# Half units of the gate and up projections by token pairs, statistics shared with ACT, low parts of eight products on POOL

## Chip, cores and metric

One Trainium2 chip, one core used. The metric is device time of one execution in microseconds (us). A core has five engines with queues of their own, each run in order: PE (TensorE), DVE (VectorE), ACT (ScalarE), POOL (GpSimd) and SP, which here only issues DMAs. They meet through semaphores.

## What is computed

For `x` (16 batches x 128 tokens x 256 channels) and `ctx` of the same shape:

```python
x = x + tanh(g_xattn) * wkv(time_decay, time_first, layernorm(x), ctx)   # k = layernorm(x), v = ctx
x = x + tanh(g_ffn) * moe(layernorm(x), gate_weight, gate_up_proj, down_proj, layer_alpha)
```

`wkv` is a recurrence over the 128 tokens of a batch, channel by channel: two decayed sums (of exp(k) and of exp(k)*v) and their quotient. `moe` has 32 experts with 96 inner channels each. The 8 largest softmax probabilities of a token are kept, those under 0.05 dropped, the rest normalised; every expert computes `silu(x @ w_gate) * (x @ w_up) @ w_down`, weighted by the token's share.

## The kernel before

**Tiling.** The 16 batches go as 8 pairs (256 tokens) through the recurrence and the layernorms, and as 4 groups of 2 pairs (512 tokens) through the experts. The 32 x 96 inner channels are cut into 24 slices of 128, so there are 4 x 24 = 96 units, numbered n. A unit is: gate and up (`project`, L679: 6 matmuls of 512 columns each), silu on ACT (L287), the product with up on DVE (`dve_prod`, L505), the product with the routing weights on DVE (`dve_h`, L512), and down (L709: 6 matmuls). Matmuls run in fp16 with each operand split in a high and a low part, three products per pair of operands. So ACT makes the high part of the hidden product (`act_high`, L294) and DVE its low part (`dve_low`, L358), both before down. Likewise each of the 24 weight slices has a high part from ACT (L236) and a low part: the first six from POOL (L353), for which ACT also scales the staged slice (L238), the others from DVE (L498).

**A pair's chain.** Statistics of x on DVE (L396, L399, L405), the power -1/2 on POOL (L349), a shift on DVE (L415), normalising on ACT (L246), transposes on PE (`pe_keys`), exp on ACT, then on DVE the product with ctx (L427), the scan (L434), the sums (L439), the reciprocal (L446), the mix (L450) and the residual (L455). After it the second layernorm: `pe_natural` (L648), statistics and shift on DVE, power on POOL, normalising on ACT (L265), `pe_normalised` (L656), and xn2 split into high (ACT, L271) and low (DVE, L459).

**Order.** Each engine's program is written out by hand: a preamble with pairs 0 and 1 whole, then a loop over m from -6 to 95 in which gate and up of unit m+6 stand beside down of unit m. `pair_at` and `routed_at` say at which m the steps of pairs 2 to 7 and the routing of a group are put. Gate goes to a ring of 2 PSUM buffers, freed by the silu, up to a ring of 3, freed by `dve_prod`, and h_hi and h_lo to rings of 3, freed by down. Routing of group 0 (24 small matmuls, L666; DVE L467 to L493; transposes L676; ACT L281) stands at m = -6 to -3. POOL's weight slices 0 to 3 are held back by `sums_ready` until DVE starts its reciprocals. A weight load on SP's queue waits for the low part of the slice four before it.

Of the kernel before, what the change touches and what calls it, by code (L numbers as in the profile page):

```python
# [11 lines left out]
P = 128  # L12
# [17 lines left out]
POOL_LOW = 6  # L30
# [6 lines left out]

LEAD = 6
HRING = 7
# [21 lines left out]
def rwkv_moe_kernel(nc, x, xt, ctx, params, gate_wt, weights, out):  # L61
    with ExitStack() as st:
# [32 lines left out]
        nm1, nm2 = sb("nm1", [P, NP, PAIR, 1]), sb("nm2", [P, NP, PAIR, 1])  # L95

# [49 lines left out]
        var1_ready, rs1_ready, nm1_ready, xn1_ready = (sem(n + "1_ready") for n in ("var", "rs", "nm", "xn"))  # L146
        var2_ready, rs2_ready, nm2_ready, xn2_ready = (sem(n + "2_ready") for n in ("var", "rs", "nm", "xn"))
# [7 lines left out]
        hh_ready, hl_ready, down_done = sem("hh_ready"), sem("hl_ready"), sem("down_done")  # L155
        evac_ready, out_done = sem("evac_ready"), sem("out_done")
        dve_step = sem("dve_step")
# [5 lines left out]
        def pair_at(m, first, second):  # L163
            for p in range(PAIR, NP):
                if base(p // 2) + (second if p % 2 else first) == m:
                    return p
            return None

        def routed_at(m, off):
            at = m - off + LEAD  # L170
            return at // NJ if at % NJ == 0 and 0 <= at // NJ < NG else None

        def wait_low(eng, j):
            if j < POOL_LOW:
                eng.wait_ge(wl_pool, j + 1)
            else:
                eng.wait_ge(wl_dve, j - POOL_LOW + 1)
# [55 lines left out]
        def weight_high(act, j):  # L233
            act.wait_ge(w_loaded[j % WRING], 16 * (j // WRING + 1))
            stage = w_stage[:, j % WRING, :]
            last = nc.scalar.activation(w_hi[:, j, :], stage, ACT.Copy, scale=WSCALE)  # L236
            if j < POOL_LOW:
                last = nc.scalar.activation(stage, stage, ACT.Copy, scale=WSCALE)  # L238
            last.then_inc(wh_ready, 1)

# [42 lines left out]
        def act_silu(act, n):  # L283
            act.wait_ge(gate_done, n + 1)
            if n >= HRING:
                act.wait_ge(hl_ready, n - HRING + 1)
            nc.scalar.activation(hidden[:, n % HRING, :], ps_gate[:, n % 2, :], ACT.Silu,  # L287
                                 scale=GU_UNSCALE).then_inc(silu_ready, 1)
# [8 lines left out]
        def _(act):  # L297
            act.dma_start(par[:], params).then_inc(par_loaded, 16)
# [20 lines left out]
            weight_high(act, 4)  # L319
            act_norm2(act, 1)  # L320
            act_norm1(act, 2)
            act_x_high(act, 1)
            act_exp(act, 2)
            act_norm1(act, 3)
            weight_high(act, 5)
            for m in range(-LEAD, NU):
                if (g := routed_at(m, 0)) is not None:
                    act_route_exp(act, g)
                if (p := pair_at(m, 1, 8)) is not None and p > 2:
                    act_exp(act, p)  # L330
                if (g := routed_at(m, 3)) is not None:
                    act_comb(act, g)
                if m + LEAD < NU:
                    act_silu(act, m + LEAD)
                if 0 <= m + 1 < NU:
                    act_high(act, m + 1)
                if (p := pair_at(m, -1, 0)) is not None and p > 3:
                    act_norm1(act, p)
                if (p := pair_at(m, 12, 21)) is not None:
                    act_norm2(act, p)  # L340
                if (p := pair_at(m, 13, 22)) is not None:
                    act_x_high(act, p)
                if POOL_LOW <= m + 10 < NJ:
# [3 lines left out]
        def pool_rsqrt(pool, ve, rs, p, ready, done):  # L347
            pool.wait_ge(ready, p + 1)
            nc.gpsimd.tensor_tensor(rs[:, p], ve[:, p], halfpow[:].unsqueeze(2), ALU.pow).then_inc(done, 1)  # L349
# [5 lines left out]

        def dve_low(dve, n):
            dve.wait_ge(hh_ready, n + 1)
            nc.vector.tensor_tensor(h_lo[:, n % SRING, :], hidden[:, n % HRING, :], h_hi[:, n % SRING, :],  # L358
                                    ALU.subtract).then_inc(hl_ready, 1)

        @block.gpsimd
        def _(pool):
            nc.gpsimd.memset(halfpow[:], -0.5).then_inc(consts_set, 1)
# [8 lines left out]
            for p in range(2):  # L372
                pool_rsqrt(pool, ve1, rs1, p, var1_ready, rs1_ready)
# [4 lines left out]
            pool_rsqrt(pool, ve2, rs2, 0, var2_ready, rs2_ready)  # L378
            pool.wait_ge(sums_ready, 2)
            pool_weight_low(pool, 2)  # L380
            pool_weight_low(pool, 3)
            pool_rsqrt(pool, ve1, rs1, 2, var1_ready, rs1_ready)
            pool_rsqrt(pool, ve2, rs2, 1, var2_ready, rs2_ready)
            pool_rsqrt(pool, ve1, rs1, 3, var1_ready, rs1_ready)
            pool_weight_low(pool, 4)
            pool_weight_low(pool, 5)
            for m in range(-LEAD, NU):
                if (p := pair_at(m, -3, -2)) is not None and p > 3:
                    pool_rsqrt(pool, ve1, rs1, p, var1_ready, rs1_ready)
                if (p := pair_at(m, 10, 19)) is not None:  # L390
                    pool_rsqrt(pool, ve2, rs2, p, var2_ready, rs2_ready)
# [10 lines left out]
        def dve_stats1(dve, ch, p):  # L402
            dve.wait_ge(x_loaded[p], 16)
            stats(ch, x_nat[:, p % XRING], st1, mv1, p)
            nc.vector.tensor_scalar(ve1[:, p], mv1[:, p, :, 1:2], EPS, None, ALU.add).then_inc(var1_ready, 1)  # L405

        def dve_stats2(dve, ch, p):
            dve.wait_ge(nat_ready, p + 1)
            stats(ch, tail_at(p).rearrange("p (s c) -> p s c", c=C), st2, mv2, p)
            nc.vector.tensor_scalar(ve2[:, p], mv2[:, p, :, 1:2], EPS, 1.0 / (XSCALE * XSCALE), ALU.add,  # L410
                                    ALU.mult).then_inc(var2_ready, 1)

        def dve_shift1(dve, p):
            dve.wait_ge(rs1_ready, p + 1)
            nc.vector.scalar_tensor_tensor(nm1[:, p], mv1[:, p, :, 0:1], -1.0, rs1[:, p], ALU.mult,  # L415
                                           ALU.mult).then_inc(nm1_ready, 1)

        def dve_shift2(dve, p):
            dve.wait_ge(rs2_ready, p + 1)
            nc.vector.scalar_tensor_tensor(nm2[:, p], mv2[:, p, :, 0:1], -1.0, rs2[:, p], ALU.mult,  # L420
                                           ALU.mult).then_inc(nm2_ready, 1)
# [8 lines left out]
        def dve_scan(dve, ch, p, kh):  # L430
            def flat(a):
                return a.rearrange("p s t -> p (s t)")

            ch.link(nc.vector.tensor_tensor_scan(flat(G[:, kh]), flat(lam[:, kh]), flat(F[:, p % 2, kh]), 0.0,  # L434
# [7 lines left out]
        def dve_inverse(dve, ch, kh, begun=None):  # L442
            den = G[:, kh, 0:PAIR, 0:T]
            if begun is not None:
                nc.vector.sem_inc(begun, 1)
# [55 lines left out]
        def dve_prod(dve, n):  # L501
            dve.wait_ge(silu_ready, n + 1)
            dve.wait_ge(up_done, n + 1)
            h = hidden[:, n % HRING, :]
            nc.vector.tensor_tensor(h, h, ps_up[:, n % 3, :], ALU.mult).then_inc(prod_ready, 1)  # L505

        def dve_h(dve, n):
            dve.wait_ge(prod_ready, n + 1)
# [15 lines left out]
        def _(dve):  # L524
# [8 lines left out]
            dve_shift1(dve, 0)  # L533
            dve_shift1(dve, 1)
# [18 lines left out]
            dve_inverse(dve, ch, 0, sums_ready)  # L553
# [4 lines left out]
            dve.wait_ge(x2_ready, 1)  # L558
            for kh in range(KH):
                dve_values(dve, ch, 1, kh)  # L560
                dve_scan(dve, ch, 1, kh)
            dve_stats2(dve, ch, 0)
            dve_sums(dve, ch, 1, 0)
            dve_sums(dve, ch, 1, 1)
            dve_shift2(dve, 0)
            dve_inverse(dve, ch, 0, sums_ready)
# [4 lines left out]
            dve_x_low(dve, 0)  # L571
            dve_stats1(dve, ch, 2)
            dve_stats2(dve, ch, 1)
            dve_shift1(dve, 2)
            dve_shift2(dve, 1)
            dve_stats1(dve, ch, 3)
            dve_shift1(dve, 3)
            dve_x_low(dve, 1)
            for m in range(-LEAD, NU):
# [4 lines left out]
                if (p := pair_at(m, 14, 23)) is not None:  # L584
                    dve_x_low(dve, p)
                if m + LEAD < NU:
                    dve_prod(dve, m + LEAD)
                if 0 <= m + 1 < NU:
                    dve_low(dve, m + 1)
                if (g := routed_at(m, 0)) is not None:  # L590
                    dve_route_weights(dve, ch, g)
                if (g := routed_at(m, 1)) is not None:
                    dve_route_spread(dve, ch, g)
                if POOL_LOW <= m + 9 < NJ:
                    dve_weight_low(dve, m + 9)
                if (p := pair_at(m, -3, -2)) is not None and p > 3:
                    dve_stats1(dve, ch, p)
                if (p := pair_at(m, -2, -1)) is not None and p > 3:
                    dve_shift1(dve, p)
                if (p := pair_at(m, 11, 20)) is not None:  # L600
                    dve_shift2(dve, p)
                if (p := pair_at(m, 2, 9)) is not None:
                    dve_values(dve, ch, p, 0)
                    dve_values(dve, ch, p, 1)
                if (p := pair_at(m, 3, 11)) is not None:
                    dve_scan(dve, ch, p, 0)
                if (p := pair_at(m, 4, 12)) is not None:
                    dve_scan(dve, ch, p, 1)
                if (p := pair_at(m, 5, 13)) is not None:
                    dve_sums(dve, ch, p, 0)  # L610
                    dve_sums(dve, ch, p, 1)
                if (p := pair_at(m, 6, 15)) is not None:
                    dve_inverse(dve, ch, 0)
                if (p := pair_at(m, 7, 16)) is not None:
                    dve_inverse(dve, ch, 1)
                if (p := pair_at(m, 8, 17)) is not None:
# [3 lines left out]
                if (p := pair_at(m, 10, 19)) is not None:  # L620
                    dve_stats2(dve, ch, p)
                if 0 <= m + 3 < NU:
# [56 lines left out]
        def project(n, gu, acc):  # L679
# [101 lines left out]
```

## Time and profile before

| | us |
|---|---|
| three runs: median (lowest to highest) | 436.46 (436.12 to 436.72) |
| profiled execution, its own time | 437.27 |
| its span in the profile | 435.5 |
| busy in the span: PE / DVE / ACT / POOL | 396.3 / 323.2 / 182.5 / 26.8 |
| granted TensorE clock, mean of the span | 0.999 |

The profile shows one execution. The span runs from the first to the last instruction; the execution's own time has 1.8 us around it. A matmul's length in the trace covers its way through the array, so starts, not lengths, give the pace of PE.

### The profile page before, as it was taken

Reading aid. Unit: us, or ns where it says so; the run is one execution under the profiler, and the core shown is the slowest. Engines: PE = TensorE matmul, PEld = TensorE weight load, DVE = VectorE, ACT = ScalarE, POOL = GpSimd, SP = SyncE. Lnnn points to the kernel's source line nnn. Section 1 sums busy time; section 2 is a strip of 40 time slices with the busy share of each in tenths; the row PEclk is TensorE's granted clock in tenths of the full one; section 3 lists DMA queues with packets and bytes.
Section 4 is the critical chain, followed back from the end, with each engine's and each line's share of the span. In section 5 each row is a group of like instructions: output and inputs, shape, how many; then the busy total and the mean of one; then the engine's idle time right before and its main releaser. Section 6 shows DMA issues by size and latency. Waiting matters only on the chain.

```text
span 435.5 us, 5334 instructions
## 1 busy us (share of the span) xinstructions
PE 396.3 (91%) x1936; PEld 186.0 (43%) x1936; DVE 323.2 (74%) x613; ACT 182.5 (42%) x310; POOL 26.8 (6%) x33
## 2 busy tenths in 40 slices
PE   1115999999999999999999999999999999999997
PEld 1012444444445444444445444444444444444442
DVE  5995599999977889787767889787756664445556
ACT  5526448364448535243248436243235323332232
POOL 2244000000011000000011000000000000000000
PEclk9999999999999999999999999999999999999999
DMA  7720154332500001000000000000000010000001
GB/s 250 259 73 37 36 177 149 110 96 87 181 2 0 2 1 48 2 0 2 0 1 2 0 17 34 2 0 0 2 0 2 0 49 2 0 2 0 2 0 48
DMA packets 11449, 18.19 MB, mean 42 GB/s; under 512 B 1184, under 2 KB 7328, under 8 KB 11424
## 3 DMA queue, kind: packets, MB, share of 16 engines
q1 hardware_dynamic: 11136, 17.83, 12.5%
q8 instruction: 15, 0.25, 0.2%
q14 instruction: 10, 0.08, 0.1%
q10 hardware_dynamic: 288, 0.04, 0.1%
HBM read 15.77 MB, written 2.10 MB: 41 GB/s over the span
## 4 chain that ended last, share of the span: by engine, by line
PE 73%; DVE 22%; issue 3%; DMA 1%; ACT 0%; POOL 0%; DVEq 0%; ACTq 0%
PE ps_acc L709 24%; PE ps_gate L685 23%; PE ps_up L685 23%; DVE G L446 3%; DVE w_lo L498 3%; DVE hidden L505 3%; DVE G L434 2%; DVE h_lo L358 2%; DVE G L439 2%; DVE st L396 1%; DVE G L450 1%; DVE hidden L512 1%; DMA x_nat<-in_x 1%; PE ps_h L666 1%; DVE F L427 1%
## 5 line engine op out<-in xcount | busy, mean ns | idle before, releaser
L287 ACT ACTIVATE hidden<-ps_gate 128x512 f32<-128x512 f32 x96 | 57.3, 597 | 211.0 <-PE ps_gate L685 210.9
L505 DVE TENSOR_TENSOR hidden<-hidden,ps_up 128x512 f32<-128x512 f32 x96 | 65.8, 686 | 94.7 <-PE ps_up L685 83.3
L709 PE MATMUL ps_acc<-h_hi,w_hi 128*128 128x512 f16 x192 | 72.8, 379 | 2.1 <-DVE h_lo L358 1.1
L685 PE MATMUL ps_up<-xn_hi,w_hi 128*128 128x512 f16 x192 | 73.3, 382 | 0.0
L685 PE MATMUL ps_up<-xn_lo,w_hi 128*128 128x512 f16 x192 | 73.3, 382 | 0.0
L685 PE MATMUL ps_gate<-xn_hi,w_lo 128*128 128x512 f16 x192 | 73.3, 382 | 0.0
L685 PE MATMUL ps_gate<-xn_lo,w_hi 128*128 128x512 f16 x192 | 73.3, 382 | 0.0
L685 PE MATMUL ps_gate<-xn_hi,w_hi 128*128 128x512 f16 x192 | 73.2, 381 | 0.0
L685 PE MATMUL ps_up<-xn_hi,w_lo 128*128 128x512 f16 x192 | 73.1, 381 | 0.0
L709 PE MATMUL ps_acc<-h_lo,w_hi 128*128 128x512 f16 x192 | 72.8, 379 | 0.0
L709 PE MATMUL ps_acc<-h_hi,w_lo 128*128 128x512 f16 x192 | 72.8, 379 | 0.0
L512 DVE TENSOR_TENSOR hidden<-hidden,comb 128x512 f32<-128x512 f32 x96 | 66.0, 688 | 1.3
L358 DVE TENSOR_TENSOR h_lo<-hidden,h_hi 128x512 f16<-128x512 f32 x96 | 65.7, 685 | 0.1
L294 ACT CAST h_hi<-hidden 128x512 f16<-128x512 f32 x96 | 58.5, 610 | 3.4 <-DVE hidden L512 3.4
L349 POOL TENSOR_TENSOR rs<-ve,halfpow 128x2 f32<-128x2 f32 x16 | 15.4, 960 | 277.4 <-DVE ve L410 250.0
L709 PEld LDWEIGHTS ps_acc<-h_hi,w_hi 128*128 128x128 f16 x192 | 18.8, 98 | 27.7 <-DVE h_lo L358 3.8
L685 PEld LDWEIGHTS ps_up<-xn_hi,w_hi 128*128 128x128 f16 x192 | 18.9, 98 | 23.0 <-issue 0.6
L685 PEld LDWEIGHTS ps_up<-xn_hi,w_lo 128*128 128x128 f16 x192 | 18.9, 98 | 23.0 <-issue 0.6
L685 PEld LDWEIGHTS ps_up<-xn_lo,w_hi 128*128 128x128 f16 x192 | 18.9, 98 | 23.0 <-issue 0.6
L685 PEld LDWEIGHTS ps_gate<-xn_hi,w_lo 128*128 128x128 f16 x192 | 18.9, 98 | 23.0 <-issue 0.6
L709 PEld LDWEIGHTS ps_acc<-h_hi,w_lo 128*128 128x128 f16 x192 | 18.8, 98 | 22.7
L446 DVE RECIPROCAL G<-G 128x256 f32<-128x256 f32 x16 | 28.0, 1749 | 0.2
(101 smaller groups left out, 324.9 us busy)
## 6 DMA issues: line engine op xcount, KB each, us to landing
w_stage<-in_weights SPq DMA_DIRECT2D x24, 384.0 KB, 3.1
x_nat<-in_x SPq DMA_DIRECT2D x8, 256.0 KB, 4.1
ctxT<-in_ctx SPq DMA_DIRECT2D x8, 256.0 KB, 5.2
xT<-in_xt SPq DMA_DIRECT2D x8, 256.0 KB, 5.8
out_y<-xT SPq DMA_DIRECT2D x8, 256.0 KB, 2.1
gate_w<-in_gate ACTq DMA_DIRECT2D x1, 32.0 KB, 2.8
par<-in_params ACTq DMA_DIRECT2D x1, 4.0 KB, 2.4
```

The costliest lines, as they stand in the source:

```text
L287: nc.scalar.activation(hidden[:, n % HRING, :], ps_gate[:, n % 2, :], ACT.Silu, scale=GU_UNSCALE).then_inc(silu_ready, 1)
L294: nc.scalar.copy(h_hi[:, n % SRING, :], hidden[:, n % HRING, :]).then_inc(hh_ready, 1)
L349: nc.gpsimd.tensor_tensor(rs[:, p], ve[:, p], halfpow[:].unsqueeze(2), ALU.pow).then_inc(done, 1)
L358: nc.vector.tensor_tensor(h_lo[:, n % SRING, :], hidden[:, n % HRING, :], h_hi[:, n % SRING, :], ALU.subtract).then_inc(hl_ready, 1)
L434: ch.link(nc.vector.tensor_tensor_scan(flat(G[:, kh]), flat(lam[:, kh]), flat(F[:, p % 2, kh]), 0.0, ALU.mult, ALU.add))
L439: ch.link(nc.vector.scalar_tensor_tensor(now, now, c_in[:, kh:kh + 1], F[:, p % 2, kh, :, 1:], ALU.mult, ALU.add))
L446: ch.link(nc.vector.reciprocal(den, den))
L498: nc.vector.scalar_tensor_tensor(w_lo[:, j, :], w_stage[:, j % WRING, :], WSCALE, w_hi[:, j, :], ALU.mult, ALU.subtract).then_inc(wl_dve, 1)
L505: nc.vector.tensor_tensor(h, h, ps_up[:, n % 3, :], ALU.mult).then_inc(prod_ready, 1)
L512: nc.vector.tensor_tensor(h, h, comb[:, n // NJ % 2, :], ALU.mult).then_inc(h_ready, 1)
L685: last = nc.tensor.matmul(acc, w[:, j, col], xx[:, kh, tok], start=(kh == 0 and i == 0), stop=(kh == KH - 1 and i == 2))
L709: last = nc.tensor.matmul(ps_acc[:, m, :], w[:, j, col], h[:, n % SRING, :], start=(j == 0 and i == 0), stop=(j == NJ - 1 and i == 2), ski ...
```

## The change

1. **Half units.** Gate and up of units 0 to 7 are computed twice over 256 columns: first for pair 0, in PE's preamble, as soon as that pair is normalised (`projection` numbers the 16 halves and the later whole units); then for pair 1, at m = -8 to -1. Silu and `dve_prod` go by halves too. Whole units begin with unit 8 at m = 2; m = 0 and 1 hold only down. The loop now starts at m = -8, and `hidden` has 8 buffers instead of 7.
2. **Order in the preamble.** PE: keys of pair 2 ahead of `pe_normalised(0)`; `pe_natural(1)` after half unit 1, `pe_normalised(1)` after half unit 4, the routing matmuls of group 0 after half unit 6. DVE: xn2's low part of pair 0 between the two reciprocals of pair 1, the weight slices 5 to 7 and the routing among the half products.
3. **Statistics on ACT.** First layernorm of pairs 2 to 7 and second layernorm of pairs 2, 4 and 6: two activations with a running sum, a scaled copy and two squares with a running sum. The shift moves from DVE to POOL, which now does the power and the product, and for ACT's statistics a third small instruction ahead of them.
4. **POOL.** It makes the low parts of the first 8 hidden products (`pool_low`) instead of DVE, and weight slices 0 to 4, 11, 12, 18 and 19 (before: 0 to 5). Slices 2 and 3 wait for the starts of pair 1's two reciprocals, slice 4 for pair 1's residual, 11, 12, 18 and 19 for reciprocals of pairs 2 and 3.

The core of the diff:

```diff
-POOL_LOW = 6
+POOL_LOWS = (0, 1, 2, 3, 4, 11, 12, 18, 19)
+OPEN = 8
+POOL_PRODUCTS = 8
-HRING = 7
+HRING = 8
+        def projection(n, half):
+            return n if n < OPEN and half == 0 else n + OPEN
+        def projected_at(m):
+            if m < 0:
+                return m + OPEN, 1
+            return (m + LEAD, None) if OPEN <= m + LEAD < NU else None
...
+        def act_stats(act, ch, src, p, tot, less, dev, ready):
+            for i in range(PAIR):
+                last = nc.scalar.activation(unread[:, i, :], src[:, i, :], ACT.Identity, accum_out=tot[:, p, i, :])
+            ch.link(last)
+            ch.link(nc.scalar.activation(less[:, p], tot[:, p], ACT.Copy, scale=-1.0 / C))
+            for i in range(PAIR):
+                last = nc.scalar.activation(unread[:, i, :], src[:, i, :], ACT.Square, bias=less[:, p, i, :],
+                                            accum_out=dev[:, p, i, :])
+            ch.link(last)
+            nc.scalar.sem_inc(ready, 1)
...
                 weight_high(act, j)
+            act_stats1(act, ch, 2)
+            act_stats1(act, ch, 3)
+            act_norm1(act, 2)
+            act_norm1(act, 3)
+            weight_high(act, 4)
             act_norm2(act, 0)
+            act_exp(act, 2)
             act_x_high(act, 0)
...
+            if dev is not None:
+                ch.link(nc.gpsimd.tensor_scalar(ve[:, p], dev[:, p], C * EPS, fold / C, ALU.add, ALU.mult))
+            ch.link(nc.gpsimd.tensor_tensor(rs[:, p], ve[:, p], halfpow[:].unsqueeze(2), ALU.pow))
+            nc.gpsimd.tensor_tensor(nm[:, p], less[:, p], rs[:, p], ALU.mult).then_inc(done, 1)
...
+            for m in range(-OPEN, NU):
+                if 0 <= m < POOL_PRODUCTS:
+                    pool_low(pool, m)
+                if (p := pair_at(m, None, -3, -2)) is not None and p > 3:
+                    pool_scale1(pool, ch, p)
+                if (p := pair_at(m, 8, None, 15)) is not None and p < 4:
+                    pool.wait_ge(sums_ready, KH * p + 1)
+                    pool_weight_low(pool, 11 if p == 2 else 18)
+                if (p := pair_at(m, 9, None, 16)) is not None and p < 4:
+                    pool.wait_ge(sums_ready, KH * p + 2)
+                    pool_weight_low(pool, 12 if p == 2 else 19)
+                if (p := pair_at(m, 12, 10, 19)) is not None:
+                    pool_scale2(pool, ch, p)
...
             dve_residual(dve, 1)
+            dve_prod(dve, 0, 0)
+            dve_prod(dve, 1, 0)
             dve_stats2(dve, ch, 1)
+            dve_weight_low(dve, 5)
+            dve_prod(dve, 2, 0)
+            dve_weight_low(dve, 6)
+            dve_prod(dve, 3, 0)
+            dve_prod(dve, 4, 0)
             dve_x_low(dve, 1)
...
             pe_natural(pe, 0)
+            pe_keys(pe, 2)
             pe_normalised(pe, 0)
+            for n in range(OPEN):
+                gate_up(pe, n, 0)
+                if n == 1:
+                    pe_natural(pe, 1)
+                if n == 4:
+                    pe_normalised(pe, 1)
+                if n == 6:
+                    pe.wait_ge(gate_split, 1)
+                    pe_logits(pe, 0)
+                    pe_logits(pe, 1)
+            for m in range(-OPEN, NU):
```

In the loop, pair 2's steps now have offsets of their own: with the loop's base of -6 for pairs 2 and 3, its reciprocals stand at m = 2 and 3, `pe_natural`, ACT's statistics and POOL's scale at m = 6. DVE's order within an m is: half or whole product, low part (unit 8 on), weight slice, at m = -1 the routing products of units 0 and 1, then pair steps, then `dve_h(m+3)`.

## Rows read from the trace of the kernel before

**Rows 1.** Page, part 2: busy tenths of PE and DVE in 40 slices of 10.9 us.
```profile
PE   1115999999999999999999999999999999999997
DVE  5995599999977889787767889787756664445556
```

**Rows 2.** Windows view: each engine's busy us (instructions), granted clock PEclk, DMA share.
```profile
0.00:40.66 40.66, 8.24 (x53) 5.79 (x54) 31.74 (x71) 19.39 (x38) 14.45 (x22) 1.00 0.49 159
54.50:114.87 60.37, 58.31 (x274) 26.54 (x273) 59.68 (x86) 32.00 (x51) 1.06 (x1) 1.00 0.44 142
114.87:431.58 316.71, 315.56 (x1556) 147.86 (x1555) 223.40 (x426) 123.77 (x211) 9.69 (x9) 1.00 0.02 6
```

**Rows 3.** Chain of waits in time order: start us, length us, what.
```profile
40.66 2.56 PE ps_gate L685 x6
43.22 2.37 PE ps_up L685 x6
51.03 0.66 PE ps_h L676 x4
...
114.87 1.29 PE ps_gate L685 x6
...
265.49 0.44 PE ps_h L636 x4
...
329.84 0.59 PE ps_h L666 x24
```

**Rows 4.** Timeline, ACT: the first and the 19th silu; the next starts at 116.20.
```profile
43.60 0.60 ACT L287 ACTIVATE hidden<-ps_gate 128x512 f32<-128x512 f32 x1
...
111.61 0.60 ACT L287 ACTIVATE hidden<-ps_gate 128x512 f32<-128x512 f32 x1 [2.04 <-PE ps_gate L685]
```

**Rows 5.** Timeline of the opening: start us, us, engine line op, out<-in, idle before.
```profile
15.76 0.83 ACT L238 ACTIVATE w_stage<-w_stage 128x768 f32<-128x768 f32 x1
...
26.40 3.54 DVE L446 RECIPROCAL G<-G 128x256 f32<-128x256 f32 x2
26.48 1.02 ACT L265 ACTIVATE xn<-ps_up,nm,rs 128x256 f32<-128x256 f32 x2 [9.89 <-DVE nm L420]
...
28.70 0.59 ACT L271 CAST xn_hi<-ps_up 128x512 f16<-128x512 f32 x1 [1.20 <-PE ps_up L656]
```

**Rows 6.** ACT groups by shape: normalising a 128x256 half, table loads before the silu.
```profile
L287 ACT ACT_TABLE_LOAD x9 | 11.5, 1283 | 0.2
L246 ACT ACTIVATE xn<-x_nat,nm,rs 128x256 f32<-128x256 f32 x16 | 8.6, 593 | 0.1
```

**Rows 7.** Timeline, DVE and POOL, where the two engines meet.
```profile
26.39 3.24 POOL L353 TENSOR_TENSOR w_lo<-w_stage,w_hi 128x768 f16<-128x768 f32 x2 [0.38 <-DVEq L445]
...
33.54 0.70 POOL L349 TENSOR_TENSOR rs<-ve,halfpow 128x2 f32<-128x2 f32 x1 [3.91 <-DVE ve L405]
...
37.46 1.64 POOL L353 TENSOR_TENSOR w_lo<-w_stage,w_hi 128x768 f16<-128x768 f32 x1
37.53 1.59 DVE L415 SCALAR_TENSOR_TENSOR nm<-mv,rs 128x2 f32<-128x2 f32 x1 [0.80 <-POOL rs L349]
...
85.38 0.68 DVE L512 TENSOR_TENSOR hidden<-hidden,comb 128x512 f32<-128x512 f32 x1
85.98 0.68 DVE L505 TENSOR_TENSOR hidden<-hidden,ps_up 128x512 f32<-128x512 f32 x1
...
85.55 1.06 POOL L349 TENSOR_TENSOR rs<-ve,halfpow 128x2 f32<-128x2 f32 x1 [41.74 <-DVE ve L410]
```

**Rows 8.** DVE groups by shape: count | busy us, mean ns | idle before.
```profile
L512 DVE TENSOR_TENSOR hidden<-hidden,comb 128x512 f32<-128x512 f32 x96 | 66.0, 688 | 1.3
L434 DVE TENSOR_TENSOR_SCAN G<-lam,F 128x516 f32<-128x516 f32 x16 | 19.6, 1228 | 0.1
L498 DVE SCALAR_TENSOR_TENSOR w_lo<-w_stage,w_hi 128x768 f16<-128x768 f32 x18 | 17.1, 951 | 0.0
L427 DVE TENSOR_TENSOR F<-F,ctxT 128x256 f32<-128x256 f32 x16 | 6.8, 422 | 0.8 <-ACT F L256 0.5
```

More of the change, by code:

```diff
@@ L154, in rwkv_moe_kernel, with pair_at @@
         sums_ready, half_done = sem("sums_ready"), sem("half_done")
-        hh_ready, hl_ready, down_done = sem("hh_ready"), sem("hl_ready"), sem("down_done")
+        hh_ready, down_done = sem("hh_ready"), sem("down_done")
+        hl_pool, hl_dve = sem("hl_pool"), sem("hl_dve")
         evac_ready, out_done = sem("evac_ready"), sem("out_done")
-        dve_step = sem("dve_step")
+        dve_step, act_step, pool_step = sem("dve_step"), sem("act_step"), sem("pool_step")
         def base(g):
             return NJ * g - 24 - LEAD
-        def pair_at(m, first, second):
+        def pair_at(m, two, even, odd):
             for p in range(PAIR, NP):
-                if base(p // 2) + (second if p % 2 else first) == m:
+                step = two if p == PAIR else odd if p % 2 else even
+                if step is not None and base(p // 2) + step == m:
                     return p
@@ L320, in _ @@
+            act_silu(act, 3, 0)
             act_norm2(act, 1)
-            act_norm1(act, 2)
+            act_silu(act, 4, 0)
             act_x_high(act, 1)
[L323 to L326, printed above, removed]
+            act_silu(act, 5, 0)
+            act_silu(act, 6, 0)
+            act_silu(act, 7, 0)
+            act_route_exp(act, 0)
+            for m in range(-OPEN, NU):
                 if (g := routed_at(m, 0)) is not None:
@@ L328, in _ @@
                     act_route_exp(act, g)
-                if (p := pair_at(m, 1, 8)) is not None and p > 2:
+                if (p := pair_at(m, None, 1, 8)) is not None:
                     act_exp(act, p)
+                if m == -2:
+                    act_comb(act, 0)
                 if (g := routed_at(m, 3)) is not None:
                     act_comb(act, g)
-                if m + LEAD < NU:
-                    act_silu(act, m + LEAD)
+                if (unit := projected_at(m)) is not None:
+                    act_silu(act, *unit)
@@ L351, in pool_weight_low, with pool_scale2 @@
+        def pool_scale2(pool, ch, p):
+            pool_rsqrt(pool, ch, p, ve2, rs2, less2, nm2, var2_ready, nm2_ready,
+                       dev2 if p > 1 and p % 2 == 0 else None,
+                       1.0 / (XSCALE * XSCALE))
         def pool_weight_low(pool, j):
@@ L499, in dve_weight_low, with dve_prod @@
                                            ALU.subtract).then_inc(wl_dve, 1)
[L501 to L505, printed above, removed]
+        def dve_prod(dve, n, half):
+            e = projection(n, half)
+            dve.wait_ge(silu_ready, e + 1)
+            dve.wait_ge(up_done, e + 1)
+            h = hidden[:, n % HRING, columns(half)]
+            nc.vector.tensor_tensor(h, h, ps_up[:, e % 3, 0:width(half)], ALU.mult).then_inc(prod_ready, 1)
         def dve_h(dve, n):
-            dve.wait_ge(prod_ready, n + 1)
+            dve.wait_ge(prod_ready, projection(n, None) + 1)
             if n % NJ == 0:
@@ L677, in pe_comb, with project @@
             last.then_inc(cT_ready, 1)
-        def project(n, gu, acc):
+        def project(n, half, gu, acc):
             g, j = n // NJ, n % NJ
-            tok = slice(g * GTOK, (g + 1) * GTOK)
+            tok = slice(g * GTOK + columns(half).start, g * GTOK + columns(half).stop)
             for kh in range(KH):
```

222 lines of the change are left out of this document (125 added, 97 removed).

## The prediction

> **What bounds the kernel now.** First the page's slices: PE idles through three and a half slices, then is full [rows 1]. DVE is full early, then until about slice 11. The windows view puts numbers on it [rows 2]. From 114.87 on PE is busy 315.56 of 316.71 us: PE sets that part, and nothing the change does there can give more than 1.15 us. From 54.5 to 114.87 DVE is busy 59.68 of 60.37 and PE 58.31: there DVE sets the pace and PE follows closely. Up to 40.66 PE works 8.24 us, while DVE walks the two pairs' chains. So what can be won is PE's wait before its first gate matmul at 40.66 [rows 3], and what DVE costs PE until 114.87.
>
> The chain of waits gives PE's prices. A gate, an up or a down is six matmuls in 1.29 us; the first gate took 2.56 and its up 2.37, so the unit that starts cold costs 4.93 instead of 2.59, 2.3 more. Four transposes are 0.44, routing matmuls 0.59, the first routing transposes 0.66 [rows 3].
>
> PE's ledger up to 114.87, where the gate of unit 19 starts (19 silus lie before it, from 43.60 to 111.61 [rows 4]): 19 x 2.59 + 13 downs x 1.29 = 66.0; cold start 2.3; transposes 0.66 + 3 x 0.44 = 2.0; sum 70.3. From 40.66 that would end at 111.0; 3.9 us were waits on DVE.
>
> **The change, part by part.** I walk the queues to the same gate.
>
> *Start of the first half unit.* ACT finishes the fourth weight slice at 16.59 [rows 5]. Then it has two statistics. None is in the trace; the nearest row is 593 ns for a 128x256 activation [rows 6]. Four, with two pairs overlapping, a small copy and three waits on itself are 2.5; with 0.1 each for reading out a running sum I take 2.9 (bounds 2.5, and 4.5 at 0.5 each). They end at 22.4. POOL's three small instructions take about 1.5 to 2.3: the power alone is 0.70, or 1.06 beside a DVE multiply [rows 7]. Two normalisations and a weight slice follow; `act_norm2(0)` starts near 26.4, as before at 26.48. Its halves, the transposes and the high part come at 28.65 [rows 5]. DVE has started its reciprocals at 26.40 as before (two in 3.54), and now splits pair 0 between them, so xn_lo lands near 29.9 and PE starts gate at 30.0: 10.7 us ahead.
>
> *Half units.* 256 columns should cost half of 1.29. Routing matmuls of 32 columns follow each other at 0.59/24 = 0.025 us [rows 3], so weight loads do not set the pace. Sixteen half units are 16 x 1.29 = 20.7. Add 2.3 cold, 0.88 for pair 1's transposes, 0.59, 0.66. Two waits enter. `pe_normalised(1)` stands behind half unit 4 and needs POOL's scale, whose power waits out DVE's weight slice 5 and whose product waits out slice 6 (951 ns each [rows 8]): 1.1. Group 0's exp now falls between silus: two more table loads of 1.283 on ACT [rows 6]; DVE waits 0.8 and PE 0.5 for it, the rings of products hide the rest (without them all 2.6). PE has all of units 0 to 7 at 30.0 + 26.7 = 56.7. Nothing is lost to halving on DVE: a 128x256 product is 0.42 [rows 8], and DVE has gaps here.
>
> *POOL's low parts.* This is where the rest goes back. POOL's 128x768 subtraction takes 1.64 [rows 7], so 512 columns take about 1.1; DVE's own takes 0.60 from start to start, like its neighbours at 85.38 and 85.98 [rows 7]. POOL and DVE exclude each other: a two-element DVE instruction begun at 37.53 beside POOL's subtraction took 1.59, to the end of POOL's, and POOL's power begun under the DVE multiply of 85.38 took 1.06 instead of 0.70 [rows 7]. Beside a reciprocal nothing is lost (3.24 and 3.54 for two each [rows 5, 7]). The low parts fall beside scans of 1.23, sums, weight slices and `dve_h` of 0.69 [rows 8], all reading two SBUF tiles: each may cost DVE nothing or 1.1, and I charge 1.1, since the blocked rows are the nearest. The Trainium skill's page "SBUF — State Buffer", section "Who interferes with whom", says that a DVE instruction with two SBUF inputs and a POOL instruction that reads SBUF block each other for a whole instruction; by it the sum is the one below, and if large instructions shared instead it would be the first rival. No row here shows a large pair of them.
>
> From 56.7: the last half product, slice 8 and `dve_h(0)` end at 58.6, ACT copies in 0.6, POOL asks at 59.3 while DVE scans until 60.4, low part 0 ends at 61.5. **PE waits 4.9 for down 0**, then 0.7 for down 1. Low part 3 stands behind slice 11 in POOL's queue, and that behind DVE's reciprocal at m = 2, which three blockings have pushed to 70.7: PE waits 1.8 at down 3, and 0.9 at down 4 behind slice 12 in the same way. Low part 7 stands behind pair 2's scale at m = 6, and that behind ACT's statistics: from the end of gate 12, silu and copy 1.1, statistics 2.9, scale about 1.9 and subtraction 1.1 are 7.0; PE has 5.2 of work meanwhile: 1.9 at down 7. From there DVE keeps up. Waits: 10.2.
>
> *Sum.* 30.0 + 66.0 + 2.3 + (0.59 + 0.66 + 5 x 0.44) + 1.6 + 10.2 = 113.6 against 114.87: **1.3 us**. Behind it both kernels are PE-bound, equal.
>
> *Costed at nothing.* DVE's statistics and shifts of pairs 4 to 7, now ACT's and POOL's: PE's 315.56 of 316.71 [rows 2] hides them either way; uncovered they would be a gain on DVE and 2.9 a pair on ACT. Slices 18 and 19 on POOL lie under reciprocals; uncovered 1.64 each. SP: slices 5 to 7 are finished earlier, so the loads queued behind them start earlier, into DMA shares under 0.5 [rows 2]. `act_exp(2)` ahead of the high part runs beside `pe_normalised(0)`, for which the high part waits anyway; uncovered it costs two activations. The eighth buffer of `hidden`: no instruction.
>
> **The rivals.** Measuring this kernel can tell about 0.2%, 0.9 us, from no change.
>
> *POOL in nobody's way*, 0.18: the blocked DVE instructions overlap POOL's after all. Then DVE reaches m = 2's reciprocal at 67, the waits at downs 1, 3 and 4 and 1.1 at down 0 vanish, and gate 19 comes 5.6 earlier than before: 430.9. For it: only tiny instructions show blocking. Against: they show it in both directions.
>
> *A smaller head start*, 0.20: statistics on ACT stand ahead of pair 0's normalisation, and every microsecond past 30.0 passes through. At 3.6 instead of 2.9 each nothing is left: 436.5. This is also the case in which the change does not start PE early as it says.
>
> *Slower: low part 7 behind ACT and POOL*, 0.12. One chain: statistics of pair 2, scale, subtraction. It decides once it is 1.3 longer than my 7.0. At the upper bounds (4.5 for the statistics; three POOL instructions of 1.5 together, each waiting out a weight slice of 0.95 [rows 8], so 4.3 for the scale) it is 4.0 longer; nearer to these than to the break-even, at 3.0 longer, it gives 435.2 + 3.0 = 438.2. For it: ACT's statistics and their read-out are the one term without a row. Against: the nearest row, 593 ns, leaves room.
>
> *Slower: PE's clock*, 0.08. The first gate's matmuls ran at half the pace of the later ones after an idle opening [rows 3], although the windows view grants 1.00 throughout [rows 2]. That pace corresponds to the lower level, 1.2 GHz. If PE falls back during its 4.9 us without work, 2.3 are lost; most hide in the waits at downs 3 and 4. Falling again at down 7 costs 2.3 in full: 437.8. The Trainium skill's page "TensorE: Matmul & The Clock Gate", Part 1, says that the gate halves the clock again after idling; the trace's cold start agrees, no row shows a second fall.
>
> **How the numbers follow.** The forecast has 0.42; its own range is 434.3 to 436.2. Against the profiled execution: span 435.5 - 1.3 = 434.2, its time 437.27 - 1.3 = 436.0; the median of the runs lies 0.8 below that execution, so 436.46 - 1.3 = **435.2**. The range 431.5 to 438.2 leaves out half of the first rival and about half of the slower ones. Faster by over 0.2%: 0.34 from the forecast and 0.18 = 0.52. Same: 0.08 and 0.16 of the head start = 0.24. Slower: 0.12, 0.08 and 0.04 = 0.24.
>
> **What would show it.** Right: first gate matmul near 30; gate of half unit 0's second part near 45; PE idle 4 to 5 us ahead of the first down and 1 to 2 at downs 3 and 7, released by POOL; DVE's scan, sums and `dve_h` beside POOL's subtractions longer by about 1; gate 19 near 113.6; all equal behind. Wrong: POOL's subtraction much over 1.1, statistics over 3 us, DVE lengths unchanged at m = -1 to 7, matmuls at half pace after 60, or new PE waits after 114.

## The result, and the profile after

The changed kernel takes 440.8 us (440.51 to 441.45), the kernel before on the same chip 436.59: ratio 1.0098, 95% interval 1.0086 to 1.0111. It is slower by 1%, 4.2 us. 435.2 was predicted, with a range that ends at 438.2. The profiled execution has a span of 439.0 us and took 440.8, so it stands for the median. Its slices of 11.0 us (against [rows 1]):

```profile
PE   2159959989989999999989999999999999999997
DVE  5996689989946889678736889678756764445546
PEclk9999969999999999999999999999999999999999
```

PE works in the third slice already and is full from the fourth on; in slices 6 and 9 it has the holes that were forecast (the first down, the down of product 7). The 8 of slices 12 and 21 was not forecast: in the kernel before every slice behind the fourth but the last shows 9. Three views find what lies there. First ACT's timeline, which gives the silu of unit 19, the point up to which the ledger was made; [rows 4] are its counterpart (the silu that followed at 116.20):

```profile
115.30 0.60 ACT L343 ACTIVATE hidden<-ps_gate 128x512 f32<-128x512 f32 x1 [2.97 <-PE ps_gate L789]
```

So up to there the change gains 0.9 us (1.3 was forecast). From this silu to the end of the span it was 319.3 us before and is 323.7 now: 4.4 lost where "both kernels are PE-bound, equal" stood. Second, PE's waits after 110 us (what it waited for: us in total, times, longest):

```profile
PE ps_h L760 <- ACT xn L320: 3.9, 2, 2.0
PE ps_acc L814 <- DVE xT L617: 1.0, 2, 0.5
```

The second row was there before, with the same 1.0. The first is new: two waits of 2 us at `pe_normalised` for ACT's second normalisation. Third, ACT's timeline around the first of them, at m = 15, and the matmuls that wait:

```profile
123.07 0.60 ACT L343 ACTIVATE hidden<-ps_gate 128x512 f32<-128x512 f32 x1 [2.78 <-PE ps_gate L789]
123.57 0.61 ACT L350 CAST h_hi<-hidden 128x512 f16<-128x512 f32 x1
124.08 0.42 ACT L279 ACTIVATE unread<-x_nat 128x256 f16<-128x256 f32 x1
124.39 0.19 ACT L279 ACTIVATION_READ_ACCUMULATOR unread<-x_nat 128x1 f32 x1
...
126.16 0.19 ACT L283 ACTIVATION_READ_ACCUMULATOR unread<-x_nat,less 128x1 f32 x1
126.51 1.02 ACT L320 ACTIVATE xn<-ps_h,nm,rs 128x256 f32<-128x256 f32 x2 [0.17 <-ACT unread L283]
...
127.59 0.66 PE L760 MATMUL ps_h<-ident,xn 128*128 128x128 f32 x4 [1.96 <-ACT xn L320]
```

In the kernel before, ACT does at the same place:

```profile
123.97 0.60 ACT L287 ACTIVATE hidden<-ps_gate 128x512 f32<-128x512 f32 x1 [2.78 <-PE ps_gate L685]
124.46 0.61 ACT L294 CAST h_hi<-hidden 128x512 f16<-128x512 f32 x1
124.97 1.03 ACT L265 ACTIVATE xn<-ps_h,nm,rs 128x256 f32<-128x256 f32 x2
...
126.36 0.60 PE L656 MATMUL ps_h<-ident,xn 128*128 128x128 f32 x4
```

There the normalisation of pair 3 follows the copy at once. After the change the statistics of pair 4 stand between: in ACT's loop step `act_stats1` comes ahead of `act_norm2`, and at m = 15 both are due. They last 2.4 us (124.08 to 126.51), and PE waits 1.96 of these. The transposes behind the wait start without a matmul ahead of them and cost 0.22 more: from the start of the last down matmul to that of the next gate it is now 2.83 us (125.25 to 128.08), before it was 0.66 (126.14 to 126.80). The same meeting comes back at 227.33 (statistics of pair 6 ahead of the normalisation of pair 5). 2 x (1.96 + 0.22) = 4.36: the loss of 4.4.

**One table for all kernels.** The silu starts in ACT's timeline cut each span in three: up to the silu of the last half unit (A), from there to that of unit 19 (B), from there to the end (C). us of the profiled execution of each:

| kernel | A | B | C |
|---|---|---|---|
| before | | | 319.3 |
| after | 56.15 | 59.15 | 323.70 |
| e1 order | 55.65 | 59.18 | 319.27 |
| e2 statistics on DVE | 54.63 | 59.17 | 319.30 |
| e3 low parts on DVE | 55.03 | 56.22 | 325.35 |
| e5 clock kept up | 55.29 | 59.16 | 325.35 |
| e6 = e1 + e3 | 54.98 | 56.20 | 319.32 |
| e7 = e6 + early products | 54.89 | 55.06 | 319.25 |
| e8 = e7 + signal held back | 55.50 | 54.53 | 319.27 |
| e10 = e1 + signal held back | 55.09 | 58.66 | 319.25 |

A has the same code in all changed kernels but varies by 1.5 (see the last section). B repeats within a few hundredths where its code is the same (after, e1 and e2; e3 and e6). C, which inherits the rounding of the span to 0.1, is within 0.07 in all kernels without the new waits; of the three with them, e3 and e5 have 1.65 more than after (see e3). That is what tells the parts apart. One execution of each kernel was traced.

### The profile page after: what moved, and what is told of

Read it like the earlier page. It is cut to its first block, busy times and chain, and to the rows that moved or that the text cites. A ratio compares the mean times of both kernels' runs of the same rounds, so it can differ in the third digit from the quotient of the medians.

```text
span 439.0 us, 5644 instructions
## 1 busy us (share of the span) xinstructions
PE 398.3 (91%) x2032; PEld 196.1 (45%) x2032; DVE 312.5 (71%) x556; ACT 207.6 (47%) x404; POOL 50.2 (11%) x69
## 4 chain that ended last, share of the span: by engine, by line
PE 77%; DVE 8%; ACT 7%; issue 3%; POOL 3%; DMA 1%; DVEq 0%; ACTq 0%
PE ps_gate L789 25%; PE ps_acc L814 24%; PE ps_up L789 24%; DVE h_lo L450 1%; DVE hidden L608 1%; DVE G L541 1%; ACT w_stage L274 1%; POOL rs L427 1%; ACT unread L283 1%; ACT w_hi L272 1%; DVE hidden L601 1%; PE ps_h L752 1%; PE ps_h L760 1%; ACT xn L320 1%; ACT unread L279 1%
## 5 line engine op out<-in xcount | busy, mean ns | idle before, releaser
L343 ACT ACTIVATE hidden<-ps_gate 128x512 f32<-128x512 f32 (+1 forms) x104 | 58.5, 564 | 197.3 <-PE ps_gate L789 197.0
L601 DVE TENSOR_TENSOR hidden<-hidden,ps_up 128x512 f32<-128x512 f32 (+1 forms) x104 | 66.9, 645 | 108.2 <-PE ps_up L789 95.2
L789 PE MATMUL ps_gate<-xn_hi,w_hi 128*128 128x512 f16 (+1 forms) x208 | 75.9, 365 | 2.2 <-DVE xn_lo L554 1.6
L789 PE MATMUL ps_up<-xn_hi,w_hi 128*128 128x512 f16 (+1 forms) x208 | 76.0, 365 | 0.0
L789 PE MATMUL ps_up<-xn_hi,w_lo 128*128 128x512 f16 (+1 forms) x208 | 76.0, 365 | 0.0
L789 PE MATMUL ps_up<-xn_lo,w_hi 128*128 128x512 f16 (+1 forms) x208 | 76.0, 365 | 0.0
L789 PE MATMUL ps_gate<-xn_hi,w_lo 128*128 128x512 f16 (+1 forms) x208 | 76.0, 365 | 0.0
L789 PE MATMUL ps_gate<-xn_lo,w_hi 128*128 128x512 f16 (+1 forms) x208 | 76.0, 365 | 0.0
L450 DVE TENSOR_TENSOR h_lo<-hidden,h_hi 128x512 f16<-128x512 f32 x88 | 62.6, 711 | 0.1
L789 PEld LDWEIGHTS ps_gate<-xn_hi,w_hi 128*128 128x128 f16 x208 | 20.5, 98 | 21.3 <-issue 2.8
L789 PEld LDWEIGHTS ps_gate<-xn_lo,w_hi 128*128 128x128 f16 x208 | 20.5, 98 | 18.8
```

The source lines that it names most:

```text
L343: nc.scalar.activation(hidden[:, n % HRING, columns(half)], ps_gate[:, e % 2, 0:width(half)], ACT.Silu, scale=GU_UNSCALE).then_inc(silu_re ...
L601: nc.vector.tensor_tensor(h, h, ps_up[:, e % 3, 0:width(half)], ALU.mult).then_inc(prod_ready, 1)
L789: last = nc.tensor.matmul(acc, w[:, j, col], xx[:, kh, tok], start=(kh == 0 and i == 0), stop=(kh == KH - 1 and i == 2))
```

## The experiments

All ran on one chip, e1 to e5 beside the kernel before at 436.74, e6 to e10 beside it at 437.21.

**e1: the order in ACT's step.**

```diff
+                if (p := pair_at(m, 15, 13, 21)) is not None:
+                    act_norm2(act, p)
                 if (p := pair_at(m, None, -3, -2)) is not None and p > 3:
                     act_stats1(act, ch, p)
...
-                if (p := pair_at(m, 15, 13, 21)) is not None:
-                    act_norm2(act, p)
```

> The changed kernel (440.8 us) with one edit: in ACT's loop step the second layernorm's normalising of a pair stands ahead of the first layernorm's statistics of the pair two further on. Theory A (order in ACT's queue): the loss is PE waiting at the transposes of pairs 3 and 5, 1.96 us and 0.22 us of slower transposes each time, because ACT normalises only after 2.4 us of statistics that nobody needs yet. Expected 440.8 - 4.3 = 436.5 us, no wait of PE at those transposes, about no change against the kernel before. Theory B (POOL's low parts block DVE) and theory C (PE's clock falls while it waits for the first down): 440.8 within 0.5, since neither place is touched.

Measured: 435.78 us (435.47 to 436.57), ratio 0.9984 (0.9975 to 0.9993). ACT's timeline and PE's transposes now:

```profile
123.09 0.61 ACT L350 CAST h_hi<-hidden 128x512 f16<-128x512 f32 x1
123.60 1.03 ACT L320 ACTIVATE xn<-ps_h,nm,rs 128x256 f32<-128x256 f32 x2
124.51 0.42 ACT L279 ACTIVATE unread<-x_nat 128x256 f16<-128x256 f32 x1
...
124.99 0.60 PE L760 MATMUL ps_h<-ident,xn 128*128 128x128 f32 x4
```

Not an instruction was added or removed; two changed places, the wait is gone, and C falls from 323.70 to 319.27, the value of before. So the whole loss of C was the order, and what is left of the change is a gain of 0.7 us by the ratio (0.3 to 1.1), which fits the 0.9 of the ledger's end.

**e2: the first statistics of pairs 4 to 7 back on DVE.**

```diff
-                if (p := pair_at(m, None, -3, -2)) is not None and p > 3:
-                    act_stats1(act, ch, p)
...
+                if (p := pair_at(m, None, -3, -2)) is not None and p > 3:
+                    dve_stats1(dve, ch, p)
```

> The changed kernel with the first layernorm's statistics of pairs 4 to 7 back on DVE, where the kernel before had them; ACT keeps all its other new work. Theory A: PE's waits at the transposes of pairs 3 and 5 vanish here too, DVE has room there: 436.5 to 436.9 us. If it were ACT's load as a whole and not the place in its queue, this gains and the run with the other order does not. Theories B and C: 440.8 within 0.5.

Measured: 435.08 us (434.86 to 436.13), ratio 0.9964 (0.9952 to 0.9977). C is 319.30, as in e1: once they are out of the normalisation's way, it makes no difference to C which engine has these statistics. The 1.0 us by which its span is under e1's is A (54.63 against 55.65), which this edit doesn't touch. Five of e2's six runs are under the lowest of e1's eleven, so the difference is not only that of two traces; its cause stays open. So e2 confirms e1 and does not show that DVE is the better place.

**e3: low parts 0 to 7 on DVE, the order as changed.**

```diff
-POOL_PRODUCTS = 8
+POOL_PRODUCTS = 0
...
-                if POOL_PRODUCTS <= m + 1 < NU:
+                if 1 <= m + 1 < NU:
...
                     dve_h(dve, 1)
+                    dve_low(dve, 0)
```

> The changed kernel with the low parts of the first 8 products back on DVE (part 4 of the change undone for them). Theory A: PE's two waits of 2 us at the transposes of pairs 3 and 5 stay; ahead of them the blocking goes away, the first down starts 1.4 us earlier and low parts 3, 4 and 7 no longer stand in POOL's queue, in exchange for 8 x 0.6 us of DVE; worked out from the trace the gate of unit 19 comes 2 to 3 us earlier: 438 to 439 us. Theory B: the whole loss is here, 436.5 us. Theory C: PE's wait ahead of the first down shrinks only from 4.7 to 3.3 us and the clock falls all the same: 440 to 441 us.

Measured: 438.1 us (437.87 to 438.42), ratio 1.003 (1.0018 to 1.0042). B falls by 2.93. With POOL at the low parts, DVE and POOL had waited for each other; their timelines in the changed kernel around the first downs:

```profile
59.28 1.23 DVE L530 TENSOR_TENSOR_SCAN G<-lam,F 128x516 f32<-128x516 f32 x1
60.55 1.73 DVE L593 SCALAR_TENSOR_TENSOR w_lo<-w_stage,w_hi 128x768 f16<-128x768 f32 x1
62.19 1.63 DVE L608 TENSOR_TENSOR hidden<-hidden,comb 128x512 f32<-128x512 f32 x1
63.75 1.22 DVE L530 TENSOR_TENSOR_SCAN G<-lam,F 128x516 f32<-128x516 f32 x1
65.01 1.47 DVE L608 TENSOR_TENSOR hidden<-hidden,comb 128x512 f32<-128x512 f32 x1
...
59.49 3.79 POOL L445 TENSOR_TENSOR h_lo<-hidden,h_hi 128x512 f16<-128x512 f32 x2 [20.71 <-ACT h_hi L350]
64.56 1.36 POOL L445 TENSOR_TENSOR h_lo<-hidden,h_hi 128x512 f16<-128x512 f32 x1 [1.28 <-ACT h_hi L350]
...
71.77 1.16 POOL L445 TENSOR_TENSOR h_lo<-hidden,h_hi 128x512 f16<-128x512 f32 x1
```

DVE's slice has 0.95 elsewhere and takes 1.73, `dve_h` 0.69 and takes 1.63 and 1.47; POOL's two subtractions, with the scan of 59.28 over their start, take 3.79; a single one, most of it beside a reciprocal, takes 1.16. The Trainium skill's page "SBUF — State Buffer", section "Who interferes with whom", calls the ports that the two engines share an exclusive lock; these rows, which no row of before had for large pairs, agree. In e3 DVE does the eight subtractions itself, at 0.70 each (L450's mean over all 96 is 703 ns), and B, the way from the last half unit to unit 19, is 2.93 us shorter. The stretching alone does not explain this. Here are B's row of the windows view (span, then busy us of PE, its weight loads, DVE, ACT and POOL) and DVE's waits for PE from 56 to 116, of after and of e3:

```profile
56.15:115.30 59.15, 51.83 (x239) 23.68 (x238) 54.37 (x64) 34.35 (x60) 20.56 (x15) 0.94 0.33 107
...
DVE hidden L601 <- PE ps_up L789: 3.7, 5, 1.1
```

```profile
55.03:111.25 56.22, 51.24 (x239) 23.68 (x238) 53.96 (x72) 34.26 (x60) 9.59 (x7) 0.97 0.36 113
...
DVE hidden L601 <- PE ps_up L790: 0.9, 1, 0.9
```

In after eight of DVE's instructions are stretched by POOL's low parts, by 0.3 to 0.9 each and 4.7 in all. That is about what DVE's own eight cost (4.8), so DVE's busy time differs by only 0.4 (54.37 against 53.96). The other 2.5 of the 2.93 is DVE's idle time, 4.8 against 2.3: POOL's low parts come late, PE waits for them (7.0 us in three waits, in e3 3.8 in two for DVE's), and DVE then waits for PE's up. What part of the lateness is the blocking, and what part POOL's queue, was not separated.

But C grows from 323.70 to 325.35. PE's wait of 1.96 came back, and behind the second one:

```profile
223.28 0.66 PE ps_h L761 x4
223.93 2.16 PE ps_gate L790 x6
226.09 2.12 PE ps_up L790 x6
```

Six matmuls are 1.29 [rows 3]; here a gate and an up take 4.28 instead of 2.58, 1.7 more, at the lower of the clock's two levels (the windows view grants 0.78 from 222 to 226 and 0.80 from 226 to 230). So e3's gain of 2.93 was real, theory A's place for it was right, and the 1.7 that it has more in C is a second price of the same wait.

**e5: PE's clock at the first down.** Twenty matmuls whose result is not read are added ahead of down 0, so that PE does not idle there:

```diff
+                if m == -1:
+                    pe.wait_ge(F_ready, KH * 3)
+                    for _ in range(20):
+                        nc.tensor.matmul(ps_acc[:, 1, :], w_hi[:, 0, 0:P], xn_hi[:, 0, 0:GTOK], start=True, stop=True,
+                                         skip_group_check=True)
```

> The changed kernel with 20 matmuls of 512 columns whose result nobody reads, put on PE ahead of the first down, where it waits 4.75 us; they take 4.3 us at full pace. Theory C (the clock): the first downs run at 1.29 instead of 2.56 us and the whole 2.3 us come back: 438.5 us. Theory A: the cold downs are paid out of PE's later waits for POOL (downs 3 and 4), so 440.8 within 0.5 although the first downs run at full pace.

Measured: 440.71 us (439.95 to 441.6), ratio 1.0084 (1.0069 to 1.0099). In the changed kernel the first downs ran at half pace (starts 0.43 apart), in windows of 56 to 62 and 62 to 66 us:

```profile
56.00:62.00 6.00, 1.25 (x10) 0.66 (x8) 5.09 (x6) 3.00 (x5) 2.50 (x2) 0.74 0.20 66
62.00:66.00 4.00, 4.00 (x12) 1.41 (x11) 3.97 (x4) 2.12 (x4) 2.65 (x2) 0.53 0.33 98
```

In e5 the same windows, and PE's waits from 56 to 115:

```profile
56.00:62.00 6.00, 5.57 (x26) 2.23 (x24) 5.95 (x7) 2.62 (x4) 3.37 (x2) 1.00 0.20 66
62.00:66.00 4.00, 3.64 (x20) 1.90 (x20) 3.97 (x4) 2.97 (x4) 1.80 (x2) 1.00 0.31 98
...
PE ps_acc L814 <- POOL h_lo L445: 4.5, 5, 1.6
```

The clock stays at 1.00 and 20 matmuls run in the 4 us instead of 12. Yet B is 59.16, as in after and e1: behind the first down PE now waits four times for POOL's low parts, 4.0 us in all (the fifth wait, 0.43, is at the first down itself), where after waits twice, 2.3 in all. The half pace at the first downs costs nothing there, because the products aren't there: theory A. B is the witness for this; the median's agreement with 440.8 is in part luck, since in the trace A is 0.86 shorter and C 1.65 longer than in after. In C it lost what e3 lost, for the same reason: half pace behind the second wait.

**e6: e1 and e3 together**, their diffs as above.

> Both edits together: ACT normalises ahead of the statistics (435.78 us alone), and the low parts of the first 8 products are back on DVE (in that trace the silu of unit 19 came 4.05 us earlier, but a wait of 1.96 us at pair 5's transposes was followed by 1.7 us at half PE pace, so only 2.7 us of it reached the end). Theory A with blocking: the two gains add, 435.8 - 4.05 = 431.7 us. If the gain of the low parts were lost to the clock or to PE-bound work later in any case: 433.1 us (435.8 - 2.7) or more.

Measured: 432.28 us (432.22 to 433.46), ratio 0.9904 (0.9888 to 0.9921). B is e3's, C is e1's: the two gains add, and without the wait there is no half pace at pair 5's transposes in this trace. At the first downs there still is (granted 0.57 from 60 to 64). The 4.05 of the expectation had 1.1 of A in it, which neither edit touches; B's 2.98 alone would give 432.8. Two of the five executions took 433.45, with a granted clock of 0.991 and 0.992 instead of 0.996; they were not traced.

**e7: e6, and the first two products ahead of the last half product.**

```diff
+                if m == -1:
+                    dve_h(dve, 0)
+                    dve_h(dve, 1)
                 if (unit := projected_at(m)) is not None:
                     dve_prod(dve, *unit)
+                if m == -1:
+                    dve_low(dve, 0)
...
-                if m == -1:
-                    dve_h(dve, 0)
-                    dve_h(dve, 1)
```

> The kernel with both edits, and in DVE's step m = -1 the two routing products of units 0 and 1 ahead of the last half product (DVE idles there for about 0.9 us) and low part 0 right behind it, ahead of weight slice 8. If PE's wait ahead of the first down (3.4 us) is worth its length: 1.9 us less, 429.8 us. If DVE's work until about 110 us sets the pace, only the idle time that is filled counts: 0.9 us less, 430.8 us.

Measured: 431.01 us (430.79 to 431.74), ratio 0.9865 (0.9851 to 0.9879). DVE's timeline, now without a POOL instruction beside it:

```profile
54.65 1.29 DVE L608 TENSOR_TENSOR hidden<-hidden,comb 128x512 f32<-128x512 f32 x2
55.85 0.41 DVE L601 TENSOR_TENSOR hidden<-hidden,ps_up 128x256 f32<-128x256 f32 x1
56.18 0.69 DVE L450 TENSOR_TENSOR h_lo<-hidden,h_hi 128x512 f16<-128x512 f32 x1
56.78 0.95 DVE L593 SCALAR_TENSOR_TENSOR w_lo<-w_stage,w_hi 128x768 f16<-128x768 f32 x1
57.65 1.23 DVE L530 TENSOR_TENSOR_SCAN G<-lam,F 128x516 f32<-128x516 f32 x1
```

In e6 DVE stood idle for 0.89 ahead of the last half product, since PE's up was not done; the two products fill that gap. B falls by another 1.14, and the time is close to the one expected if only the filled gap counts (430.8). One thing more changed: PE's wait ahead of the first down shrank from 3.44 to 1.41, and the clock stayed at 1.00, which in e6 fell to 0.57 from 60 to 64 (the same window, e6 and e7):

```profile
60.00:64.00 4.00, 3.95 (x14) 1.50 (x13) 3.93 (x6) 1.90 (x4) 0.00 (x0) 0.57 0.26 87
```

```profile
60.00:64.00 4.00, 4.00 (x23) 2.04 (x21) 3.96 (x6) 2.87 (x4) 0.00 (x0) 1.00 0.33 104
```

In e7 PE then waits three more times for DVE's low parts (3.6 us in four waits, in e6 3.4 in one), so DVE still sets the pace there; how much of the 1.14 is the clock's was not separated. e7 is the best of these kernels, 1.35% under before.

**e8 and e10: POOL's signal held back until the low part ahead is done.** In e8 on e7, in e10 on e1:

```diff
                 if (p := pair_at(m, 8, 6, 15)) is not None:
+                    if p == 3:
+                        dve.wait_ge(hl_dve, m + 2 - POOL_PRODUCTS)
                     dve_inverse(dve, ch, 0)
                 if (p := pair_at(m, 9, 7, 16)) is not None:
+                    if p == 3:
+                        dve.wait_ge(hl_dve, m + 2 - POOL_PRODUCTS)
                     dve_inverse(dve, ch, 1)
```

> As the run with the early routing products, and DVE waits for its own last low part before it tells POOL that a reciprocal of pair 3 begins. In the changed kernel's trace POOL starts slice 18 at 99.92, 2.1 us ahead of the reciprocal at 102.04, because the signal is given when the low part ahead of it is only queued; that low part then takes 1.75 instead of 0.69 us, the next 1.54. Theory (the signal comes too early): both low parts return to 0.69 and the unit after them comes up to 1.9 us earlier on DVE; PE's own work caps it at 0.5 us: 0 to 0.5 us less than the run without. Rival (POOL's slice costs the same wherever it lies): no change, the reciprocals take longer instead.

> The kernel with ACT's order mended (435.78 us) and the same wait before POOL's signal for pair 3, with POOL still making the first 8 low parts. Theory: low parts 10 and 11 return to 0.69 us; gate of unit 19 up to 0.5 us earlier, 435.3 us. Rival: no change, 435.8 us.

`sums_ready`, which sends POOL to its slice, is counted up ahead of the reciprocal by DVE's queue, and that happens while the low part before it has not yet run. In e1 POOL's slice therefore lies over the low part and not under the reciprocal:

```profile
99.44 1.65 POOL L440 TENSOR_TENSOR w_lo<-w_stage,w_hi 128x768 f16<-128x768 f32 x1 [8.27 <-DVEq L540]
...
99.89 1.75 DVE L450 TENSOR_TENSOR h_lo<-hidden,h_hi 128x512 f16<-128x512 f32 x1
101.56 1.74 DVE L541 RECIPROCAL G<-G 128x256 f32<-128x256 f32 x1
```

In e10 the low part takes its 0.68 and the slice lies under the reciprocal:

```profile
99.31 0.68 DVE L450 TENSOR_TENSOR h_lo<-hidden,h_hi 128x512 f16<-128x512 f32 x1
100.14 1.75 DVE L541 RECIPROCAL G<-G 128x256 f32<-128x256 f32 x1
...
100.13 1.64 POOL L440 TENSOR_TENSOR w_lo<-w_stage,w_hi 128x768 f16<-128x768 f32 x1 [9.53 <-DVEq L540]
```

Measured: e8 431.17 us (430.88 to 431.47), ratio 0.9866 (0.9853 to 0.9879), the same as e7; e10 435.14 us (434.42 to 435.94), ratio 0.9957 (0.9942 to 0.9971). B falls by 0.53 in e8 (against e7) and by 0.52 in e10 (against e1). In the times e8 does not show it: its profiled execution had an A that is 0.61 longer than e7's, and A varies by more than the effect. The ratio of e10 is under e1's beyond both intervals, but its A is 0.56 shorter as well. So half a microsecond in the trace is what two pairs of traces agree on; that it shortens the kernel isn't shown.

## Why the prediction was wrong

**The ledger up to unit 19 held.** The first gate matmul starts at 29.33 (30.0 in the ledger), half units end at 56.8 (56.7), PE waits 4.75 for the first down (4.9), released by POOL, and 1.6 at the down of product 7 (1.9). The silu of unit 19 gains 0.9 on before, where 1.3 was forecast for its gate. Some of this is luck: the start was 0.7 early, and the half units took 0.7 longer than in the ledger. Statistics take 2.1 to 2.4 a pair on ACT, not 2.9; reading out the running sum is an instruction of its own (190 ns in the group of L279) that starts 0.1 before the activation ahead of it ends, so that it costs about 0.1. The 0.7 at down 1 and 1.8 and 0.9 at downs 3 and 4 came out as a single wait of 0.7: PE's downs at half pace arrived later than assumed, and the time stands in PE's work instead of in its waits. In e5, at full pace, the waits at downs 1, 3 and 4 are there (0.4, 1.3 and 0.8) and B is the same: here the two are interchangeable.

**The step that failed** is "Behind it both kernels are PE-bound, equal", with its reason under *Costed at nothing*: "DVE's statistics and shifts of pairs 4 to 7, now ACT's and POOL's: PE's 315.56 of 316.71 [rows 2] hides them either way". The windows row says that PE had almost no waits *as the queues were ordered then*: it bounds what can be gained there, 1.15 us, and not what can be lost. It says nothing on what happens when 2.4 us are put into the queue of an engine on which PE depends. ACT had ample time (123.77 of 316.71 busy), but it works in order, and `act_norm2`, which PE needs at the next m, stood behind. The diff showed it: both calls are due at m = 15, and their order is a few lines of the loop. The part named the cost if the cover is gone, "2.9 a pair on ACT", and did not ask where in the queue it lands. What it measured is 2.18 of PE's time at each of the two places where a normalisation stands behind, 4.4 in all. e1 is the proof: with the order alone exchanged, C gives back the whole 4.4, and 440.8 becomes 435.78, 0.6 from the forecast (of these 5.0, 0.5 is A).

**The rivals.** None of them was this one. *POOL in nobody's way* is refuted: the exclusion is there, 0.8 to 0.9 for four neighbours and 0.3 to 0.4 for four more, where the sum charged 1.1 each, and POOL's low parts cost 2.93 us against DVE's own. *A smaller head start* did not come: the first gate matmul was 0.7 earlier than in the ledger. *Low part 7 behind ACT and POOL* stayed at 1.6. *PE's clock* was right that the clock falls during the idle time ahead of the first down and that this hides in later waits (e5); the second fall that it feared at down 7 came instead in e3 and e5 behind the new wait. Of the signs listed for "wrong", two came: "matmuls at half pace after 60" (61.5 to 65.8), which cost nothing, and "new PE waits after 114", which cost it all.

**Why the low parts belong on DVE.** The forecast charged POOL's work with 10.2 us of waits and still let it pay, since it never asked for the alternative's price. DVE needs 0.6 from start to start for each, 4.8 for eight. The exclusion costs it as much (4.7), so moving them frees nothing, and PE gets them later.

## What to carry to other kernels

Work that is "hidden" by a bound engine is hidden only if nothing that the bound engine waits for stands behind it in the same queue: for every call put into an engine's step, list the later calls of the step that are due at the same m, and who waits for them within one step. Put work for other stages behind those that feed the next step, not ahead of them. Moving small SBUF work from DVE to POOL, while DVE is the pace-setter and reads two SBUF tiles, bought nothing here: eight moved subtractions, 4.8 us of DVE's time, stretched DVE's neighbours by 4.7.

## What the runs showed of the hardware that was not expected

**The same short wait can bring the clock down or not.** The wait of 1.96 us for the normalisation was followed by full pace in the changed kernel's profile (both times) and at its first place in e3 and in e5, and by eight matmuls at half pace (starts 0.43 apart) at its second place in e3 and in e5: the same wait behind the same matmuls, and 1.7 us more or less. Two of e5's five runs, at 440.0, have a granted clock of 1.000 over their span, the two slowest, at 441.1 and 441.6, have 0.995 and 0.996: so it looks as if it also changed between executions of one kernel. In e1, e2, e6 and e10, which have no such wait, the executions that took longest (3 of 11, 1 of 6, 2 of 5, 2 of 6) are those with 0.991 or 0.992, the others have 0.995 or 0.996; none of the former was traced. The Trainium skill's page "TensorE: Matmul & The Clock Gate", Part 1, has the gate fall after idling; these rows show it for a wait of 2 us, and show it absent for the same one.

**The opening varies by when the clock rises.** A's spread of 1.5 us comes mostly from PE's first half units: the matmuls of the changed kernel run at half pace from 29.33 until the transposes of `pe_natural(1)`, begun at 34.41, are done, those of e2 from 29.07 until 32.2 (starts 0.21 apart, then 0.11). The other traces lie between. Windows of 26 to 41, after and e2, both granted 1.00:

```profile
26.00:41.00 15.00, 12.14 (x78) 9.51 (x79) 10.87 (x20) 8.75 (x17) 6.87 (x5) 1.00 0.38 120
```

```profile
26.00:41.00 15.00, 12.40 (x92) 10.05 (x93) 11.86 (x22) 8.94 (x17) 6.89 (x5) 1.00 0.41 132
```

PE is busy for about as long and has run 14 matmuls less. The granted clock does not show this first half pace, here as in the kernel before [rows 2, 3]: after an idle opening it has to be read from the distance of matmul starts. What decides when the clock rises there was not found.

**A count raised from DVE's queue runs ahead of DVE.** `sem_inc` ahead of the reciprocal released POOL at 99.44 in e1, when the low part queued before it started only at 99.89. Where a signal is to mean "the work ahead is done", it has to hang on that work's own count, as in e8 and e10.
